# Encoder layers of a fused decoder kernel: the residual copy ahead of a PSUM take, the last take behind the gelus, two projections ahead of the first Hartley matmul

## The chip, the cores and the metric

The kernel runs on one core of a Trainium2 chip. The metric is the time of one execution on the device in microseconds (us). A core has TensorE (matmuls, written PE in profiles; its weight loads PEld), VectorE (DVE), ScalarE (ACT), GpSimd (POOL) and SyncE (SP, which issues the DMAs here). Each engine works off its own instructions in the order in which the program lists them; engines wait for one another on semaphores.

## The reference

The input x is [8, 128, 128] in float32: 1024 rows of 128. Six stages follow one another: a Performer layer, a cross attention, a mixture of experts, an attention block called L1_attn, a second cross attention and a second mixture. The change touches L1_attn alone, which is four layers (E = 128, 16 heads of 8) of this:

```python
def _attention(x, aw, ab, pw, pb):
    qkv = (x @ aw + ab).reshape(B, S, H, 3 * HD)
    q, k, v = jnp.split(qkv, 3, axis=-1)
    qk = _hamilton(_to_quaternion(q), _to_quaternion(k))
    qkv_p = _hamilton(qk, _to_quaternion(v))
    f = jnp.fft.fftn(qkv_p.astype(jnp.complex64), axes=(-3, -2))
    out = jnp.fft.ifftn(f * _spectral_filter(S), axes=(-3, -2)).real
    a = out[..., 0] * (1.0 + 0.1 * _modulation(S))
    return a.reshape(B, S, E) @ pw + pb
def _layer(x, p):
    x = x + _attention(_layernorm(x, ln1w, ln1b), aw, ab, pw, pb)
    h = _layernorm(x, ln2w, ln2b)
    h = jax.nn.gelu(h @ fw + fb, approximate=False) @ mw + mb
    return x + h
```

`_to_quaternion(x)` stacks x, its difference along the sequence, a roll along the heads, and cos(x). `_hamilton` multiplies two quaternions. Only component 0 of the result is used.

## The kernel before

The 1024 rows are two halves of 512 columns (4 blocks of 128). Four layers of two halves make 8 **units**; unit u is half u % 2 of layer u // 2. `steps(half_step)` runs nine steps, n = 0 to 8, on every engine; step n carries unit u = n in its attention half, unit o = n - 1 in its MLP half, and begins unit nx = n + 1. Either of the first two is missing at the ends (o at n = 0, u at n = 8), and nx is missing from n = 7 on. So two chains, of different units, are interleaved by hand in the order of each engine's instructions.

The chain of one unit, with the engine and the line of its instruction in the profile:

- `turn` (TensorE, L1573) transposes four blocks of `xhat`; `take_norm` (ScalarE, L1475) copies them out of PSUM as `l_xnT`.
- `project` (TensorE, L1590) makes six projections, numbered 0 to 5, in PSUM banks 1, 3, 2, 2, 1, 2. `take_q(u, n)` (ScalarE, L1483) takes projection n to SBUF as `l_q`; here it is called take n. Projections 3 and 5 wait until the bank that they share has been taken.
- `turns` (ScalarE, L1491 and L1493), `reduce` (TensorE, L1595) and `cosine` (ScalarE, L1498 and L1501, the second a Sin) make cos(x) for each of the three operands q, k, v, with its argument reduced.
- `differ` (VectorE, L1361) makes the differences, three for each unit.
- `hamilton` (VectorE, L1406) runs 17 products and sums, called products 1 to 17 here; product 13 waits for all six takes.
- `hartley` (TensorE, L1601) accumulates four matmuls in bank 7; they wait for products 13, 14, 16 and 17.
- `filtered` (VectorE, L1368) multiplies the result by the spectral filter as `l_z`, in two instructions.
- `bias`, `stream` and `out` (TensorE, L1607, L1613, L1619) sum bias, residual x and the projected attention in bank 4 (semaphore p_in).
- `statistics` (VectorE, L1343 to L1350) reads bank 4, GpSimd takes the reciprocal root of the variance (L1313), and **`keep`** (ScalarE, L1508) copies bank 4 to `l_x`, the residual of the MLP half (semaphore x1). It waits for p_in and for the statistics' first pass. `normalise` (VectorE, L1355) waits for both the root and x1, and writes `xhat`.
- `turn`, `take_norm`, `fc` (TensorE, L1630, banks 4, 5, 6, 4), `gelu` (ScalarE, L1514, four instructions) and `mproj` (TensorE, L1639, 128-column pieces in bank 7, semaphore y_in). The fourth block of `fc` waits for the first gelu, whose bank it uses again.
- Bank 7 is read by `statistics` of the next unit on that half, copied by a second `keep` (semaphore x2), and normalised again.

Each 128x512 float32 matmul appears in the profile as a pair of instructions, so "x2" is one matmul. `switch` (ScalarE, L1524) is a dummy activation of one element that makes ScalarE load the table of Gelu or of Sin ahead of need. `keep_warm` (TensorE, L66) runs matmuls whose result nobody reads.

In a step, VectorE's order is: differences 0 and 1, product 1, filter (o), product 2, statistics (o, bank 4), products 3 and 4, normalise (o), product 5, product 6, difference 2, products 7 to 9, statistics (o, bank 7), products 10 and 11, normalise (nx), products 12 to 17. TensorE's order is: Hartley 1 to 3 (o), reduce 0, out (o), projections 2 and 3, reduce 1, projections 4 and 5, bias and transposes (o), residual, fc, mproj, bias and residual (u), reduce 2, keep_warm, transposes (nx), Hartley 0 (u), projections 0 and 1 (nx). No DMA is issued inside the steps by any engine but SyncE, which issued its loads at the stage's start.

Of the kernel before, what the change touches and what calls it, by code (L numbers as in the profile page):

```python
# [1225 lines left out]
LW1, LB1, LW2, LB2, LQB, LFC = 0, 1, 2, 3, 4, 4 + NQ  # L1226
# [19 lines left out]
def stage_layers(nc, S, A):  # L1246
# [4 lines left out]
    with ExitStack() as c:  # L1251
# [27 lines left out]
        def first_norm(u):  # L1279
            return u if u < 2 else 2 * u - 1  # L1280

        def second_norm(u):
            return 2 * u + 2 if u < UNITS - 1 else 2 * u + 1
# [6 lines left out]
        with nc.Block() as block:  # L1290
# [174 lines left out]
            @block.scalar  # L1465
            def _(act):
                act.wait_ge(cst, 10)
                act.wait_ge(in_c, 64)
                act.wait_ge(wc_in, 1)
                act.activation(wc[:].rearrange("p l d -> p (l d)"), psum[:, 7], ACT.Copy).then_inc(wc_out, 1)  # L1470

                def take_norm(u, i, w, b):
                    h, l = u % 2, u // 2
                    act.wait_ge(N.turned, i + 1)
                    act.activation(xnT[:, h], psum[:, 0], ACT.Identity, scale=cols[:, l, w:w + 1], bias=cols[:, l, b:b + 1]  # L1475
                                   ).then_inc(N.xT, 1)

                def take_q(u, n):
                    h, l, c_ = u % 2, u // 2, ORDER[n]
                    act.wait_ge(q_in, u * NQ + n + 1)  # L1480
                    if n in X_AT and u >= 2:
                        act.wait_ge(ham, (u - 2) * STEPS + STEPS)
                    act.activation(Q[:, h, 2 * (c_ % 2), KQV[c_ // 2]], psum[:, Q_BANK[n]], ACT.Identity,  # L1483
                                   bias=cols[:, l, LQB + c_:LQB + c_ + 1]).then_inc(q_out, 1)

                def turns(u, n):
                    x, y = Q[:, u % 2, 0, KQV[n]], Q[:, u % 2, 3, KQV[n]]
                    act.wait_ge(q_out, u * NQ + X_AT[n] + 1)
                    if u >= 2:
                        act.wait_ge(ham, (u - 2) * STEPS + STEPS)  # L1490
                    act.activation(y, x, ACT.Identity, scale=float(0.5 / np.pi), bias=rnd[:, 0:1]).then_inc(rr, 1)  # L1491
                    act.wait_ge(rr, u * 3 + n + 1)
                    act.activation(y, y, ACT.Identity, bias=rnd[:, 1:2]).then_inc(kk, 1)  # L1493

                def cosine(u, n):
                    y, c_ = Q[:, u % 2, 3, KQV[n]], 2 * n
                    act.wait_ge(red, u * 3 + n + 1)
                    act.activation(y, psum[:, Q_BANK[X_AT[n]]], ACT.Abs, bias=cols[:, u // 2, LQB + c_:LQB + c_ + 1]  # L1498
                                   ).then_inc(absd, 1)
                    act.wait_ge(absd, u * 3 + n + 1)  # L1500
                    act.activation(y, y, ACT.Sin, scale=-1.0, bias=halfpi[:]).then_inc(cosd, 1)  # L1501

                def keep(u, i, bank, got, done):
                    x = xl[:, HB * (u % 2):HB * (u % 2) + HB]
                    act.wait_ge(got, u + 1)
                    if i is not None:
                        act.wait_ge(N.stats, i + 1)
                    act.activation(x, psum[:, bank].rearrange("p (b d) -> p b d", b=HB), ACT.Copy).then_inc(done, 1)  # L1508

                def gelu(u):  # L1510
                    h, l = u % 2, u // 2
                    for f in range(LFB):
                        act.wait_ge(h_in, u * LFB + f + 1)
                        act.activation(gT[:, h, f], psum[:, 4 + f % 3], ACT.Gelu, bias=cols[:, l, LFC + f:LFC + f + 1]  # L1514
                                       ).then_inc(g_out, 1)

                switched = [0]

                def switch(func):

                    if switched[0]:
                        act.wait_ge(tables, switched[0])
                    switched[0] += 1
                    act.activation(spare[:, 0:1], spare[:, 1:2], func).then_inc(tables, 1)  # L1524

                def begin(u):
                    take_norm(u, first_norm(u), LW1, LB1)
                    for n in range(2):
                        take_q(u, n)
                    turns(u, 0)  # L1530

                def half_step(u, o, nx):
                    if u is not None:
                        turns(u, 1)
                        cosine(u, 0)
                        take_q(u, 2)
                        take_q(u, 3)
                        cosine(u, 1)
                        take_q(u, 4)
                        take_q(u, 5)  # L1540
                    if o is not None:
                        keep(o, second_norm(o), 4, p_in, x1)
                        switch(ACT.Gelu)
                        take_norm(o, second_norm(o), LW2, LB2)
                        gelu(o)
                    if u is not None:
                        turns(u, 2)
                        if o is not None:
                            switch(ACT.Sin)
                    if o is not None:  # L1550
                        keep(o, None if nx is None else first_norm(nx), 7, y_in, x2)
                    if u is not None:
                        cosine(u, 2)
                    if nx is not None:
                        begin(nx)

                begin(0)
                steps(half_step)

            @block.tensor  # L1560
            def _(pe):
# [7 lines left out]
                def turn(u, hat):  # L1569
                    h = u % 2  # L1570
                    for k in range(HB):
                        pe.wait_ge(hat, u * HB + k + 1)
                        m = pe.transpose(psum[:, 0, k * P:(k + 1) * P], xhat[:, HB * h + k], ident[:])  # L1573
                    m.then_inc(N.turned, 1)

                def project(u, first, end):

                    h, l = u % 2, u // 2
                    pe.wait_ge(in_q[l], 16)
                    pe.wait_ge(N.xT, first_norm(u) + 1)  # L1580
                    for n in range(first, end):
                        if n in (0, 1) and u:
                            pe.wait_ge(absd, u * 3 - (0, 1)[n])
                        if n == 2 and u:
                            pe.wait_ge(q_out, u * NQ)
                        if n in (3, 5):
                            pe.wait_ge(q_out, u * NQ + R_AT[n // 2 - 1] + 1)
                        if n == 4:
                            pe.wait_ge(absd, u * 3 + 1)
                        pe.matmul(psum[:, Q_BANK[n]], wqkv[:, l, ORDER[n]], xnT[:, h], start=True, stop=True).then_inc(q_in, 1)  # L1590
# [52 lines left out]
                def half_step(u, o, nx):  # L1643
                    if o is not None:
                        hartley(o, 1, 4)
                    if u is not None:
                        reduce(u, 0)
                    if o is not None:
                        out(o)
                    if u is not None:  # L1650
                        project(u, 2, 4)
                        reduce(u, 1)
                        project(u, 4, NQ)
                    if o is not None:
                        bias(o, 1, 7)
                        turn(o, hat2)
                        pe.wait_ge(x1, o + 1)
                        stream(o, 7)
                        fc(o)
                        mproj(o)  # L1660
                    if u is not None:
                        bias(u, 0, 4)
                        if u >= 2:
                            pe.wait_ge(x2, u - 1)
                        stream(u, 4)
                        reduce(u, 2)
                    if nx is not None:
                        if o is not None:
                            keep_warm(pe, S, 0, WARM)
                        turn(nx, hat1)  # L1670
                    if u is not None:
                        if o is not None:
                            pe.wait_ge(x2, o + 1)
                        hartley(u, 0, 1)
                    if nx is not None:
                        project(nx, 0, 2)

                pe.wait_ge(wc_out, 1)
                pe.wait_ge(N0.hat, 2)
# [425 lines left out]
```

## Time and profile before

| | us |
|---|---|
| median of 3 runs | 707.49 |
| lowest, highest | 707.3, 708.85 |
| profiled execution, its time | 708.73 |
| profiled execution, its span on the core | 706.9 |
| encoder layers, from the first transposes to the last residual copy | about 387 to 649 |

A profile shows one execution. "Busy" is the time in which an engine runs instructions. In a list of groups or in the list in order of time, a bracket such as `[3.86 <-ACT l_x L1508]` gives the engine's idle time ahead of that instruction and what ended it. Ends of matmuls are modelled, and matmuls are pipelined: the next one of a run starts before the end shown of the one ahead of it.

### The profile page before, as it was taken

What the parts mean: (1) busy time and instruction counts of PE and PEld (TensorE: products, weight loads), DVE (VectorE), ACT (ScalarE), POOL (GpSimd) and SP (SyncE); (2) the same over time, 40 slices, a digit from 0 to 9 for tenths busy, and PEclk for the clock granted to TensorE, in tenths of its full rate; (3) what the DMA queues carried; (4) which work ended last, traced back from release to release, by engine and by line L of the source; (5) the groups of instructions that cost most, each with busy time, mean ns of one, the idle gap of its engine ahead of it and who ended that gap; (6) DMA issues with size and microseconds to landing.
All of it is one profiled execution on the core that took longest, in us unless ns stands there. A gap on an engine that the chain in (4) does not pass through costs nothing. (4 is left out here: it accounts for less than half of the span.)

```text
span 706.9 us, 9045 instructions
## 1 busy us (share of the span) xinstructions
PE 601.1 (85%) x3213; PEld 349.4 (49%) x3213; DVE 470.9 (67%) x1020; ACT 327.3 (46%) x515; POOL 95.9 (14%) x96
## 2 busy tenths in 40 slices
PE   4998899989598997899994869898998988987776
PEld 3343477766355554466664234343544434344435
DVE  2476465664748885444447587887979779782864
ACT  2333344544246552422220637576576666743640
POOL 1001222200165421000002000110101111001010
PEclk9999699999979999799997789999999999998655
DMA  9000000000030001301105000000000000000000
GB/s 307 7 0 0 1 1 2 1 2 0 1 90 2 1 2 28 137 17 30 30 0 149 28 0 1 0 1 1 0 1 0 1 0 1 0 0 1 1 0 31
DMA packets 11000, 15.50 MB, mean 22 GB/s; under 512 B 2768, under 2 KB 7760, under 8 KB 10704
## 3 DMA queue, kind: packets, MB, share of 16 engines
q1 hardware_dynamic: 10960, 14.97, 6.7%
q8 instruction: 24, 0.39, 0.2%
q14 instruction: 16, 0.13, 0.1%
HBM read 14.44 MB, written 0.52 MB: 21 GB/s over the span
## 5 line engine op out<-in xcount | busy, mean ns | idle before, releaser
L1590 PE MATMUL psum<-l_xnT,l_wqkv 128*128 128x512 f32 x96 | 52.8, 663 | 7.2 <-ACT l_q L1483 6.2
L1406 DVE TENSOR_TENSOR l_r<-l_r,l_t 128x1024 f32<-128x1024 f32 x48 | 57.1, 1218 | 0.1
L1313 POOL TENSOR_TENSOR rstd<-rstd,nhalf 128x4 f32<-128x4 f32 x16 | 25.0, 1563 | 229.1 <-DVE rstd L1350 229.1
L1406 DVE TENSOR_TENSOR l_t<-l_q 128x1024 f32<-128x1024 f32 (+1 forms) x32 | 55.4, 1751 | 0.4 <-ACT l_q L1483 0.4
L1483 ACT ACTIVATE l_q<-psum,l_cols 128x512 f32<-128x512 f32 x48 | 32.0, 682 | 43.7 <-PE psum L1590 43.7
L1078 ACT ACTIVATE m_sg<-psum 128x512 f32<-128x512 f32 x32 | 19.0, 597 | 59.4 <-PE psum L1176 59.4
L1112 DVE TENSOR_TENSOR m_fT<-m_sg,psum 128x512 f32<-128x512 f32 x32 | 21.9, 687 | 32.8 <-ACT m_sg L1078 32.8
L1355 DVE TENSOR_SCALAR xhat<-l_x,mv,rstd 128x128 f32<-128x128 f32 x64 | 17.8, 341 | 28.4 <-ACT l_x L1508 27.0
L1175 PE MATMUL psum<-xT,m_wg 128*128 128x512 f32 x64 | 34.7, 626 | 1.5 <-DVE m_fT L1112 1.5
L1590 PEld LDWEIGHTS psum<-l_xnT,l_wqkv 128*128 128x128 f32 x96 | 18.7, 208 | 32.5 <-issue 18.9
L1184 PEld LDWEIGHTS psum<-m_wd,m_fT 128*128 128x128 f32 x256 | 30.8, 192 | 6.7 <-issue 6.7
L862 DVE TENSOR_REDUCE x_max<-psum 128x4 f32<-128x512 f32 x32 | 21.9, 685 | 18.0 <-PE psum L969 18.0
L1176 PE MATMUL psum<-xT,m_wu 128*128 128x512 f32 x64 | 33.6, 607 | 0.0
L851 POOL TENSOR_TENSOR x_km<-x0kT,headmask 128x2048 f32<-128x2048 f32 x8 | 29.7, 3714 | 28.4 <-PE psum L969 26.9
L922 ACT ACTIVATE x_e<-x_e 128x512 f32<-128x512 f32 x32 | 20.2, 630 | 28.8 <-DVE x_e L864 28.8
L969 PE MATMUL psum<-x_km,x_qT 128*128 128x512 f32 x64 | 32.3, 594 | 0.9 <-issue 0.9
L1639 PEld LDWEIGHTS psum<-l_wm,l_g 128*128 128x128 f32 x256 | 29.8, 192 | 3.8 <-issue 3.8
L1184 PE MATMUL psum<-m_wd,m_fT 128*128 (+1 forms) x256 | 30.8, 275 | 0.0
L1630 PE MATMUL psum<-l_xnT,l_wf 128*128 128x512 f32 x64 | 30.1, 614 | 0.7
L1639 PE MATMUL psum<-l_wm,l_g 128*128 128x128 f32 x256 | 29.9, 275 | 0.0
L1514 ACT ACTIVATE l_g<-psum,l_cols 128x512 f32<-128x512 f32 x32 | 22.0, 687 | 15.7 <-PE psum L1630 15.7
L1595 PE MATMUL psum<-l_q,l_minus_turn 128*128 128x512 f32 x48 | 25.6, 616 | 2.2 <-ACT l_q L1493 2.1
(263 smaller groups left out, 1276.7 us busy)
## 6 DMA issues: line engine op xcount, KB each, us to landing
l_wqkv<-in_lwqkv_dram SPq DMA_DIRECT2D x4, 384.0 KB, 5.2
m_wg<-in_mwg_dram SPq DMA_DIRECT2D x8, 128.0 KB, 2.3
m_wu<-in_mwu_dram SPq DMA_DIRECT2D x8, 128.0 KB, 2.4
m_wd<-in_mwd_dram SPq DMA_DIRECT2D x1, 1024.0 KB, 7.0
l_wf<-in_lwf_dram SPq DMA_DIRECT2D x4, 256.0 KB, 5.5
l_wm<-in_lwm_dram SPq DMA_DIRECT2D x1, 1024.0 KB, 7.5
xres<-in_x_dram SPq DMA_DIRECT2D x1, 512.0 KB, 3.8
p_wkT<-in_pwkT_dram SPq DMA_DIRECT2D x1, 512.0 KB, 4.2
```

The lines of the kernel that those rows point to most:

```text
L851: pool.tensor_tensor(km[:, n % 2], kT[:, None, n * P:(n + 1) * P].broadcast_to([P, XH, P]), S.headmask[:, :, None].broadcast_to([P, XH, P] ...
L969: pe.matmul(psum[:, k], qT[:, n * P:(n + 1) * P], km[:, j, k * XHC:(k + 1) * XHC].rearrange("p h n -> p (h n)"), start=True, stop=True).th ...
L1175: pe.matmul(psum[:, h], wg[:, j, fb * P:(fb + 1) * P], xT[:, h * HALF:(h + 1) * HALF], start=True, stop=True)
L1176: pe.matmul(psum[:, 2 + h], wu[:, j, fb * P:(fb + 1) * P], xT[:, h * HALF:(h + 1) * HALF], start=True, stop=True).then_inc(gu, 1)
L1184: m = pe.matmul(psum[:, 4 + 2 * j + h, q * P:(q + 1) * P], fT[:, j, 2 * fb + h, q * P:(q + 1) * P], wd[:, one(e * MFB + fb), :].rearrange( ...
L1313: pool.tensor_tensor(S.rstd[:, h], S.rstd[:, h], S.nhalf[:, 0:HB], ALU.pow).then_inc(N.rstd, 1)
L1406: dve.tensor_tensor(out, x, y, op).then_inc(ham, 1)
L1483: act.activation(Q[:, h, 2 * (c_ % 2), KQV[c_ // 2]], psum[:, Q_BANK[n]], ACT.Identity, bias=cols[:, l, LQB + c_:LQB + c_ + 1]).then_inc(q ...
L1590: pe.matmul(psum[:, Q_BANK[n]], wqkv[:, l, ORDER[n]], xnT[:, h], start=True, stop=True).then_inc(q_in, 1)
L1595: pe.matmul(psum[:, Q_BANK[X_AT[n]]], turn_[:], Q[:, u % 2, 3, KQV[n]], start=False, stop=True, skip_group_check=True).then_inc(red, 1)
L1630: pe.matmul(psum[:, 4 + f % 3], wf[:, l, f * P:(f + 1) * P], xnT[:, h], start=True, stop=True).then_inc(h_in, 1)
L1639: m = pe.matmul(psum[:, 7, k * P:(k + 1) * P], gT[:, h, f, k * P:(k + 1) * P], wm[:, l * LFB + f], start=False, stop=(f == LFB - 1 and k = ...
```

## The change

ScalarE: the first `keep` of unit o moves from behind take 5 to between take 2 and take 3. Take 5 moves from in front of the `keep` to behind the four gelus. `take_norm` of the second layer norm moves in front of the dummy activation that loads the Gelu table. TensorE: projections 0 and 1 of unit nx move in front of the first Hartley matmul of unit u, and of the wait for x2 that precedes that matmul. No instruction is added or removed, and no wait of an instruction changes.

```diff
@@ -1534,16 +1534,18 @@
                         turns(u, 1)
                         cosine(u, 0)
                         take_q(u, 2)
+                    if o is not None:
+                        keep(o, second_norm(o), 4, p_in, x1)
+                    if u is not None:
                         take_q(u, 3)
                         cosine(u, 1)
                         take_q(u, 4)
-                        take_q(u, 5)
                     if o is not None:
-                        keep(o, second_norm(o), 4, p_in, x1)
+                        take_norm(o, second_norm(o), LW2, LB2)
                         switch(ACT.Gelu)
-                        take_norm(o, second_norm(o), LW2, LB2)
                         gelu(o)
                     if u is not None:
+                        take_q(u, 5)
                         turns(u, 2)
                         if o is not None:
                             switch(ACT.Sin)
@@ -1668,12 +1670,12 @@
                         if o is not None:
                             keep_warm(pe, S, 0, WARM)
                         turn(nx, hat1)
+                    if nx is not None:
+                        project(nx, 0, 2)
                     if u is not None:
                         if o is not None:
                             pe.wait_ge(x2, o + 1)
                         hartley(u, 0, 1)
-                    if nx is not None:
-                        project(nx, 0, 2)
```

## Rows read from the trace of the kernel before

**Rows 1.** The page's first part: busy us, share of the span, instructions of each engine.

```profile
PE 601.1 (85%) x3213; PEld 349.4 (49%) x3213; DVE 470.9 (67%) x1020; ACT 327.3 (46%) x515; POOL 95.9 (14%) x96
```

**Rows 2.** Sums by window: stretch and length, busy (instructions) by engine, clock, DMA, GB/s.

```profile
422.36:605.69 183.33, 163.02 (x565) 82.64 (x564) 156.35 (x288) 122.69 (x180) 20.47 (x12) 1.00 0.00 1
```

**Rows 3.** Waits of VectorE, 414 to 640 us: total, times, longest.

```profile
DVE xhat L1355 <- ACT l_x L1508: 27.0, 7, 3.9
```

**Rows 4.** VectorE in order of time, one step: start, us, instruction, idle time before.

```profile
480.88 1.42 DVE L1361 TENSOR_TENSOR l_q<-l_q 128x508 f32<-128x508 f32 x2
...
483.47 0.76 DVE L1368 TENSOR_TENSOR l_z<-psum,l_filt 128x256 f32<-128x256 f32 x2
...
486.80 1.29 DVE L1406 TENSOR_TENSOR l_r<-l_q 128x512 f32<-128x512 f32 x2
491.96 1.11 DVE L1355 TENSOR_SCALAR xhat<-l_x,mv,rstd 128x128 f32<-128x128 f32 x4 [3.86 <-ACT l_x L1508]
...
499.19 2.28 DVE L1406 TENSOR_TENSOR l_t<-l_q 128x2048 f32<-128x2048 f32 x1
501.70 0.89 DVE L1343 BATCH_NORM_STATS2 stats<-psum 128x6 f32<-128x128 f32 x4 [0.22 <-PE psum L1639]
```

**Rows 5.** GpSimd in order of time, the same step.

```profile
486.86 1.50 POOL L1313 TENSOR_TENSOR rstd<-rstd,nhalf 128x4 f32<-128x4 f32 x1 [12.21 <-DVE rstd L1350]
```

**Rows 6.** ScalarE in order of time, the same step.

```profile
486.08 0.69 ACT L1483 ACTIVATE l_q<-psum,l_cols 128x512 f32<-128x512 f32 x1 [0.31 <-PE psum L1590]
487.99 0.69 ACT L1483 ACTIVATE l_q<-psum,l_cols 128x512 f32<-128x512 f32 x1 [1.22 <-PE psum L1590]
...
491.33 0.59 ACT L1508 ACTIVATE l_x<-psum 128x512 f32<-128x512 f32 x1
491.94 1.28 ACT L1524 ACT_TABLE_LOAD   x1
...
493.49 0.78 ACT L1475 ACTIVATE l_xnT<-psum,l_cols 128x512 f32<-128x512 f32 x1
495.55 0.69 ACT L1514 ACTIVATE l_g<-psum,l_cols 128x512 f32<-128x512 f32 x1 [1.28 <-PE psum L1630]
...
502.68 0.60 ACT L1508 ACTIVATE l_x<-psum 128x512 f32<-128x512 f32 x1 [0.99 <-DVE stats L1343]
```

**Rows 7.** TensorE's matmuls in order of time, the same step.

```profile
486.82 1.12 PE L1590 MATMUL psum<-l_xnT,l_wqkv 128*128 128x512 f32 x2 [0.78 <-ACT l_q L1483]
...
490.45 1.12 PE L1607 MATMUL psum<-l_rows,ones 1*128 1x512 f32 x2
492.36 1.10 PE L1573 MATMUL psum<-ident,xhat 128*128 128x128 f32 x4 [0.78 <-DVE xhat L1355]
...
494.42 3.67 PE L1630 MATMUL psum<-l_xnT,l_wf 128*128 128x512 f32 x8
```

**Rows 8.** TensorE's matmuls in order of time, end of step 0 and start of step 1.

```profile
407.46 0.60 PE L1573 MATMUL psum<-ident,xhat 128*128 128x128 f32 x4
414.04 2.08 PE L1601 MATMUL psum<-l_r,l_hart 128*128 128x512 f32 x2 [5.97 <-DVE l_r L1406]
415.90 3.62 PE L1590 MATMUL psum<-l_xnT,l_wqkv 128*128 128x512 f32 x4
419.32 3.01 PE L1601 MATMUL psum<-l_r,l_hneg 128*128 128x512 f32 x6
```

**Rows 9.** ScalarE in order of time, end of step 0.

```profile
409.01 0.76 ACT L1475 ACTIVATE l_xnT<-psum,l_cols 128x512 f32<-128x512 f32 x1
```

**Rows 10.** VectorE in order of time, end of step 0 and start of step 1.

```profile
415.75 1.29 DVE L1406 TENSOR_TENSOR l_r<-l_r,l_q 128x512 f32<-128x512 f32 x2
...
422.36 0.76 DVE L1368 TENSOR_TENSOR l_z<-psum,l_filt 128x256 f32<-128x256 f32 x2 [0.26 <-PE psum L1601]
```

**Rows 11.** Sums by window, columns as in rows 2, 414 to 419 us.

```profile
414.00:419.00 5.00, 4.96 (x6) 2.19 (x7) 3.43 (x5) 0.69 (x1) 0.00 (x0) 0.50 0.00 0
```

**Rows 12.** VectorE in order of time, the filter of the last unit (n = 8).

```profile
632.60 0.76 DVE L1368 TENSOR_TENSOR l_z<-psum,l_filt 128x256 f32<-128x256 f32 x2 [1.48 <-PE psum L1601]
```

## The prediction

> **What bounds the kernel now.** I read the page's first part, then the sums by window over the encoder layers, then VectorE's waits there, then one step on each engine in order of time. The page shows TensorE busy for 85% of the span and VectorE for 67% [rows 1], but that is a mean over stages. The edit lies in the encoder layers. Call F the start of the filter product of a step (L1368): from the first F, 422.36 [rows 10], to the one at 605.69, six periods take 183.33 us, 30.55 each, and VectorE is busy for 156.35 of them with TensorE granted its full 2.4 GHz throughout [rows 2]. So VectorE has 27 us of idle time there in 183, and its waits say where: `xhat` (the second layer norm's normalisation) waits for ScalarE's `l_x` (the residual copy `keep`) 7 times, 27.0 us in all, 3.9 the longest [rows 3]. That is once for each step with both a unit `u` in its attention half and a unit `o` in its MLP half (n = 1 to 7).
>
> One step in order of time shows why. F is 483.47; VectorE finishes its third and fourth product at 486.80 + 1.29 = 488.09 and then stands until 491.96 [rows 4]. GpSimd's reciprocal root, also needed, is there at 486.86 + 1.50 = 488.36 [rows 5]. The copy is what is late: it runs at 491.33 to 491.92, behind takes 3, 4, 5 and a cosine in ScalarE's order, although ScalarE had idle time of 1.22 us ahead of take 3 at 487.99 [rows 6], and its inputs (the projection and the statistics, whose result starts the root at 486.86) were complete. TensorE waits too: its bias pair starts at 490.45, its transposes at 492.36 with 0.78 put down to `xhat` [rows 7].
>
> **Part 1: the copy in front of take 3.** It needs only p_in and the first pass of the statistics. Take 2 ends at 486.08 + 0.69 = 486.77, the copy takes 0.59, so it is done at 487.4, inside the 1.22 us gap [rows 6]: take 3 keeps its 487.99 and nobody behind it is delayed. Its cost is nothing as long as that gap is there; if it closed, takes 3 and 4 would slip by 0.6 at most. The normalisation then starts when the root is there, 488.36 plus about 0.1, so 488.45: 3.5 us earlier, and products 5 to 9 follow 3.5 us earlier.
>
> **What is late next.** The following work of VectorE is the statistics of the MLP's output (`stats` from bank 7, 501.70), which before waited 0.22 for TensorE [rows 4]. Product 9 will now end at 499.19 + 2.28 - 3.5 = 498.0, and the question is when TensorE has the output. TensorE's queue in front of it is: projection 3 at 486.82, a reduction, projections 4 and 5, the bias at 490.45, four transposes, the residual, eight pieces of the first MLP matmul at 494.42, then the second MLP matmul [rows 7]. From 486.82 to the bias it is full and nothing there moves. After the bias pair the next piece can start one pair's pitch later, about 0.97 (the eight pieces in 3.67 have a pitch of (3.67 - 0.59) / 7 = 0.44, the first of a group 0.54): 491.42, where the transposes waited until 492.36. That is 0.94 gained. With all four `xhat` there (488.45 + 1.11 = 489.6), four transposes take 0.60 as in the one place where nothing held them [rows 8], not 1.10 [rows 7]: 0.50 gained. Together 1.44. ScalarE's take_norm moves from 493.49 to 492.05, the first MLP matmul from 494.42 to 492.98 (the residual pair between ends its pitch at 492.8), and everything to the output's statistics with it.
>
> **Part 2: take_norm in front of the Gelu table, take 5 behind the gelus.** Before, the table load (1.28) and its dummy (0.2) lay under the wait for the transposes [rows 6]. Now they follow take_norm: 492.05 + 0.78 + 1.5 = 494.33 for the first gelu, where its input is there at 495.55 - 1.44 = 494.11. The first gelu is 0.2 late. TensorE's fourth column block needs that gelu's bank at 492.98 + 0.54 + 5 x 0.44 = 495.7, and the gelu ends at 495.02; the second MLP matmul needs it later still. So the cost is nothing, under a cover of 0.7 us. Take 5 now runs after the fourth gelu (492.98 + 1.13 + 3 x 0.86 + 0.69, about 497.4), to 498.0; who waits for it is product 13, after the second normalisation, at 507 in the old frame, so 7 us of cover. Queued behind it: the turns of the third operand (1.4), the Sin table (1.5), to 500.9, then the second copy, which waits for the statistics anyway, at 502.68 - 1.5 = 501.2 [rows 6]. Cover 0.3; a loss of up to 0.5 here would still be hidden since the root on GpSimd is the later input of the next normalisation.
>
> *The table load, by page and by row.* The row shows the load at 491.94, 0.02 after the copy ended, and take_norm's start 1.55 after it [rows 6]. The Trainium skill, page "ScalarE: Activation LUTs", section "What ACT_TABLE_LOAD costs", gives about 1.28 us and a drain of about 1.38 on top, 2.66 for a switch. No drain shows in this row; by the page's figure the first gelu would come 1.4 later. I take the row. What a late gelu would do is a rival below.
>
> **Part 3: projections 0 and 1 in front of the first Hartley matmul.** In a steady step the Hartley chain (4 pairs, 0.87 each at 2.4 GHz) waits for product 13, the two projections do not. Moving them up removes TensorE's idle time before that matmul and ends the chain about 0.9 us earlier; but the filter product comes behind two differences and product 1 on VectorE, which start at 480.88 and end at 483.47 without a gap [rows 4]. So it gains nothing there, except that the reduction is out of the way of `out`: 0 to 0.15 a step, I take 0.06. It delays the first Hartley matmul, whose chain ends about 0.75 before it is needed. **Per steady step: 1.44 + 0.06 = 1.5**, six periods: **9.0 us** (bounds 1.3 and 1.9: 7.8 to 11.4).
>
> Where Part 3 counts is the step from unit 0 to unit 1. TensorE's transposes end there at 408.1 [rows 8], `xnT` is ready at 409.01 + 0.76 = 409.77 [rows 9], but both projections stand behind the Hartley matmul until 415.90; TensorE is idle for 5.97 us, and its clock is then granted at 0.50, 1.2 GHz, from 414 to 419 [rows 8, 11]. VectorE ends unit 0 at 415.75 + 1.29 = 417.04 and filters only at 422.36 [rows 10]. With the projections at 409.9, takes 0 and 1 are done by 413 and the differences start at 417.04; with the 2.59 us from 480.88 to 483.47 [rows 4], VectorE could filter at 419.7, a gain of 2.66. The Hartley matmul must be ready too. At 2.4 GHz its third pair starts when product 16 is there, 416.5, and the fourth ends at 418.5: no limit. At 1.2 GHz a pair takes 1.71 (two in 415.90 to 419.32 [rows 8]): 414.04 + 1.86 + 2 x 1.71 + 0.9 = 420.2, a gain of about 2.0 (with the reduction then in the way of `out`, 1.8). Which clock holds is open: the idle stretch is broken by 1.8 us of matmuls. I take 2.3, between the two, with bounds **1.8 and 2.66**.
>
> The Trainium skill, page "TensorE: Matmul & The Clock Gate", section "Part 1: The HAM clock gate", says that activity releases the throttle and idleness restores it; the fall after the 5.97 us agrees. By it the projections would make 2.66 the likelier end, 0.4 us more than I take.
>
> **The last step with both units (n = 7)** has no next unit, so no statistics of the output stand in VectorE's order. Nothing catches its 3.5 us: products 10 to 17, the Hartley chain and the filter at 632.60 (which waited for TensorE [rows 12]) follow. TensorE's own order (output, bias, residual, reduction) frees it about when product 13 is there. I take **3.5** (3.2 to 3.7). In n = 8 the table load is hidden behind the first MLP matmul: 0.
>
> **Sum:** 9.0 + 2.3 + 3.5 = 14.8 us (12.8 to 17.8). The profiled execution had a span of 706.9 and a time of 708.73; it becomes 693.9. The median of the runs, 707.49, is 1.2 lower, so **692.7**. The later stages, partly at 1.2 GHz, start at another moment; I allow 1 us either way.
>
> **Rivals.**
> A: the output is ready in time and nothing stops VectorE again: 3.5 in six steps plus 5.8 = 26.8, **680.7**. For it: VectorE is busy for only 26.06 of each 30.55 [rows 2]. Against it: TensorE's queue above, which has only 1.44 to give. 4%.
> B: the table switch becomes the bound. With 1.4 us more between take_norm and the first gelu, that gelu ends at 496.4 and the fourth block waits 0.7 to 0.9: 0.9 a step back, 5.4 in all, **698.1**. Against it: the row of the load. 6%.
> C: the transposes cannot start at 491.42, because TensorE's ends are modelled and the bias pair ends later than shown; the steady steps gain nothing and 5.8 stay, **701.7**. 5%.
> D, slower: the moved projections leave TensorE's idle time in another place (between transposes and take_norm, and before `out`), and the clock falls there as it did after 408. One such fall lasts about 5 us or more (414 to 419 [rows 11]) and costs half of it or a little over, 3.4. In each of six steps that is 20.4: 692.7 + 20.4 = **713.1**. It decides from the fifth fall on. Against it: steady steps with a gap of 1.7 us kept 1.00 [rows 2], and the stage gets denser. 3%.
> E: the change doesn't do what it says, since the new wait takes back all and the first step gains nothing: **707.5**. 2%.
>
> **How the numbers follow.** The forecast has 80%, its own range is 689 to 696.3 (14.8 between 12.8 and 17.8, with the 1 us of the later stages). To leave out no more than 2 in 10 the range reaches to B: 688.8 to 698.2. About 0.2% (1.4 us) is what a measurement of this kernel can tell from no change. Faster by more: forecast, A, B and C, 95%; within: E, 2%; slower: D, 3%.
>
> **What would show it.** The period from F to F becomes 29.05. VectorE's waits of `xhat` for `l_x` vanish; `xhat` waits about 0.4 for GpSimd instead; `stats` waits for the second MLP matmul (L1639) 2.2 us in each of six steps, 13 in all. Four transposes of the second norm take 0.60 and stand right behind the bias. The first gelu starts 1.5 after take_norm's end. Between unit 0 and 1 the filter is 1.8 to 2.7 earlier. It is wrong if `stats` does not wait (A), if the gelus hold the fourth block (B), if TensorE stays idle ahead of the transposes (C), or if the clock is under 1.00 in the steady steps (D).

## The result and the profile after

The changed kernel takes 687.77 us (median of 4 runs, 687.63 to 688.12) against 707.39 for the kernel before on the same chip: a ratio of 0.9718, 95% interval 0.9703 to 0.9734, faster. In a repetition, 689.58 (5 runs, 687.94 to 689.85), ratio 0.9737 (0.9721 to 0.9754). The forecast was 692.7 with a range from 688.8 to 698.2, so the direction was right, the gain of 14.8 was too small by about 5, and the time lies 1.0 under the range. The repetition lies inside it.

VectorE's waits over the encoder layers, 405 to 630 us of the changed kernel (columns as in rows 3):

```profile
DVE stats L1343 <- PE psum L1641: 14.5, 6, 2.4
DVE xhat L1355 <- POOL rstd L1313: 3.8, 8, 1.2
DVE l_z L1368 <- PE psum L1603: 1.4, 1, 1.4
```

The wait of [rows 3], 27.0 us for the residual copy, is gone. In its place `stats` waits for TensorE's second MLP matmul, six times, 14.5 us in all. The forecast had said 2.2 for each and 13 in all, and 0.4 for GpSimd (0.37 in the step shown below).

The six periods from the first filter product to the seventh, and the 5 us in which the Hartley chain of unit 0 runs (sums by window):

```profile
417.56:591.10 173.54, 161.35 (x565) 81.68 (x564) 155.00 (x289) 122.36 (x180) 20.04 (x12) 1.00 0.00 1
412.00:417.00 5.00, 4.22 (x9) 1.73 (x10) 4.97 (x8) 1.51 (x3) 0.00 (x0) 1.00 0.00 0
```

The first answers to [rows 2]: 173.54 / 6 = 28.92 in place of 30.55. The second answers to [rows 11]: TensorE is granted 2.4 GHz where it had 1.2.

One step of the changed kernel in order of time, VectorE:

```profile
475.41 0.75 DVE L1368 TENSOR_TENSOR l_z<-psum,l_filt 128x256 f32<-128x256 f32 x2
...
480.32 1.11 DVE L1355 TENSOR_SCALAR xhat<-l_x,mv,rstd 128x128 f32<-128x128 f32 x4 [0.37 <-POOL rstd L1313]
...
492.25 0.89 DVE L1343 BATCH_NORM_STATS2 stats<-psum 128x6 f32<-128x128 f32 x4 [2.41 <-PE psum L1641]
...
502.00 1.28 DVE L1361 TENSOR_TENSOR l_q<-l_q 128x508 f32<-128x508 f32 x2
503.19 1.22 DVE L1406 TENSOR_TENSOR l_r<-l_q 128x1024 f32<-128x1024 f32 x1
504.33 0.75 DVE L1368 TENSOR_TENSOR l_z<-psum,l_filt 128x256 f32<-128x256 f32 x2
```

ScalarE and TensorE in the same step:

```profile
478.52 0.59 ACT L1508 ACTIVATE l_x<-psum 128x512 f32<-128x512 f32 x1
479.84 0.69 ACT L1483 ACTIVATE l_q<-psum,l_cols 128x512 f32<-128x512 f32 x1 [0.73 <-PE psum L1592]
...
484.05 0.78 ACT L1475 ACTIVATE l_xnT<-psum,l_cols 128x512 f32<-128x512 f32 x1 [1.34 <-PE psum L1575]
484.85 1.28 ACT L1524 ACT_TABLE_LOAD   x1
486.14 0.20 ACT L1524 ACTIVATE l_spare<-l_spare 128x1 f32<-128x1 f32 x1
486.25 1.40 ACT L1514 ACTIVATE l_g<-psum,l_cols 128x512 f32<-128x512 f32 x2
```

```profile
475.88 1.16 PE L1621 MATMUL psum<-l_wc,l_z 128*128 128x128 f32 x8 [0.20 <-DVE l_z L1368]
...
478.68 1.12 PE L1592 MATMUL psum<-l_xnT,l_wqkv 128*128 128x512 f32 x2 [0.78 <-ACT l_q L1483]
...
482.31 1.12 PE L1609 MATMUL psum<-l_rows,ones 1*128 1x512 f32 x2
483.36 0.66 PE L1575 MATMUL psum<-ident,xhat 128*128 128x128 f32 x4
...
484.97 3.67 PE L1632 MATMUL psum<-l_xnT,l_wf 128*128 128x512 f32 x8
```

Counted from the filter product F = 475.41, the copy starts at 3.11, inside ScalarE's gap (0.73 of it are left ahead of take 3), the normalisation at 4.91 (forecast 4.98), the transposes stand behind the bias and take 0.66, the first MLP matmul starts at 9.56 (forecast 9.51), the first gelu 1.4 after take_norm's end, and the statistics at 16.84 (forecast 501.70 - 1.44 - 483.47 = 16.79). The Gelu table's load costs 1.28 and the dummy activation follows it after 0.01. The Trainium skill, page "ScalarE: Activation LUTs", section "What ACT_TABLE_LOAD costs", gives a drain of about 1.38 on top of the load; this step shows none, as the one before the change showed none.

Both kernels and every kernel below can be cut at the same places. "Start" runs from the copy `l_wc` that opens the encoder layers to the first filter product, "period" from filter to filter (mean of the six), "last period" from the seventh filter to the eighth, "close" from there to the last sum of the layers, "tail" from that sum through the two last stages to the end. All from the one profiled execution of each, in us; the time is the median of its runs. The e, b and d kernels are those of the experiments below.

| kernel | start | period | last period | close | tail | time |
|---|---|---|---|---|---|---|
| before | 36.15 | 30.55 | 26.90 | 16.11 | 58.24 | 707.39 |
| changed | 33.09 | 28.92 | 23.33 | 15.82 | 55.86 | 687.77 |
| changed, again | 33.08 | 28.92 | 23.33 | 15.86 | 55.84 | 689.58 |
| e1 ScalarE part alone | 36.22 | 29.26 | 23.42 | 16.69 | 56.05 | 694.56 |
| e2 TensorE part alone | 33.10 | 30.22 | 26.82 | 16.13 | 56.06 | 701.52 |
| e3 copy alone on ScalarE | 33.09 | 29.57 | 23.89 | 17.10 | 56.75 | 694.51 |
| e4 e1 and warm matmuls | 33.29 | 29.26 | 23.42 | 16.10 | 56.45 | 691.23 |
| d1 changed, one product more | 33.09 | 28.92 | 23.33 | 16.95 | 55.74 | 690.06 |
| d2 changed, two more | 33.08 | 28.92 | 23.33 | 18.13 | 59.32 | 693.79 |
| d3 before, one product more | 36.15 | 30.55 | 26.90 | 17.25 | 55.92 | 706.96 |
| b1 early bias | 33.14 | 27.92 | 23.33 | 17.07 | 56.75 | 681.97 |
| b2 and projection 5 late | 33.14 | 27.68 | 26.86 | 16.11 | 58.27 | 684.85 |
| b3 and take_norm first | 33.14 | 27.12 | 23.32 | 16.08 | 55.90 | 679.20 |

(e2's period leaves out one of 31.44, of which more below.) In front of the layers all kernels are the same, yet these executions reach `l_wc` at 384.0 to 386.2. The profiled execution of the changed kernel got there at 384.5, that of the kernel before at 386.2: 1.7 of the difference between these two spans is no effect of the change. The repetition got there at 386.2 too, so it is the fair partner: 706.9 - 687.8 = 19.1 us, made of 3.07 in the start, 6 x 1.64 = 9.8 in the periods, 3.57 in the last period, 0.25 in the close and 2.4 in the tail.

The tail is the least certain of these. The profiled execution of the kernel before, 708.73, is 1.3 above its median, and no other execution of it has a profile. The parts ahead of the tail sum to 16.7; the medians differ by 19.6 in the first comparison and by 17.8 in the second (707.40 and 689.58), which leaves 2.9 and 1.1 for the tail and for what lies ahead of the layers.

### The profile page after: what moved, and what is told of

It reads as the page before. It is cut to its first block and busy times, and to the rows that moved or that the text cites. A ratio compares the mean times of both kernels' runs of the same rounds, so it can differ in the third digit from the quotient of the medians.

```text
span 686.1 us, 9045 instructions
## 1 busy us (share of the span) xinstructions
PE 591.5 (86%) x3213; PEld 341.8 (50%) x3213; DVE 469.4 (68%) x1020; ACT 326.8 (48%) x515; POOL 95.5 (14%) x96
## 5 line engine op out<-in xcount | busy, mean ns | idle before, releaser
L1592 PE MATMUL psum<-l_xnT,l_wqkv 128*128 128x512 f32 x96 | 51.6, 649 | 14.5 <-ACT l_q L1483 6.2
L1483 ACT ACTIVATE l_q<-psum,l_cols 128x512 f32<-128x512 f32 x48 | 32.8, 683 | 26.0 <-PE psum L1592 26.0
L851 POOL TENSOR_TENSOR x_km<-x0kT,headmask 128x2048 f32<-128x2048 f32 x8 | 29.7, 3716 | 28.3 <-PE psum L969 26.8
L1498 ACT ACTIVATE l_q<-psum,l_cols 128x512 f32<-128x512 f32 x24 | 16.5, 687 | 22.9 <-PE psum L1597 22.9
L248 DVE TENSOR_REDUCE p_diag<-p_sq 128x16 f32<-128x1024 f32 x8 | 9.8, 1220 | 25.1 <-ACT p_sq L318 25.1
## 6 DMA issues: line engine op xcount, KB each, us to landing
l_wqkv<-in_lwqkv_dram SPq DMA_DIRECT2D x4, 384.0 KB, 5.1
```

Source lines behind the costliest of these rows:

```text
L851: pool.tensor_tensor(km[:, n % 2], kT[:, None, n * P:(n + 1) * P].broadcast_to([P, XH, P]), S.headmask[:, :, None].broadcast_to([P, XH, P] ...
```

## The experiments

**Which part carries what.** e1 has the first hunk of the diff alone, e2 the second alone.

> The ScalarE part alone; TensorE's order as before. My theory: the six steady periods (filter to filter) are about 29.1 (the same TensorE queue sets them), the last step keeps its 3.5, and what is lost against the changed kernel is the step from unit 0 to unit 1 (3.05) and 0.1 to 0.25 a steady step: 691 to 692.5. Rival, that the projections in front of the Hartley matmul carry the steady gain too: periods of 29.5 or more, 694 or more.

> The TensorE part alone; ScalarE's order as before. My theory: only the step from unit 0 to unit 1 gains (3.0), steady periods 30.3 to 30.55: 703 to 704.4. Rival, that the steady steps gain by it alone: periods under 30.2 and a time under 702.

e1 took 694.56 (693.79 to 695.47, ratio 0.9812, 0.9787 to 0.9838) with periods of 29.26; e2 took 701.52 (700.53 to 702.88, ratio 0.9918, 0.9893 to 0.9943) with periods of 30.22. So ScalarE's part gains 1.29 a step and TensorE's part 0.33, and 1.62 is what both give together: they add. ScalarE's part carries most, as I had said, but TensorE's part gains five times the 0.06 that I gave it. Neither time lies in what I expected, e1 by 2 above it, e2 by 1.5 below it; e2 took less than the 702 that I had set for the rival, and its periods are at the edge of the rival's 30.2. The table shows that e1's close is 0.9 longer than the changed kernel's and e2's tail 2.2 shorter than the kernel's before.

Where the 0.33 is can be read on VectorE ahead of the same filter product, with take 1 on ScalarE and the end of the Hartley chain on TensorE; first e1, then e2:

```profile
535.86 1.42 DVE L1361 TENSOR_TENSOR l_q<-l_q 128x508 f32<-128x508 f32 x2
537.20 1.22 DVE L1406 TENSOR_TENSOR l_r<-l_q 128x1024 f32<-128x1024 f32 x1
538.45 0.42 DVE L1368 TENSOR_TENSOR l_z<-psum,l_filt 128x256 f32<-128x256 f32 x1
...
535.88 0.69 ACT L1483 ACTIVATE l_q<-psum,l_cols 128x512 f32<-128x512 f32 x1 [0.17 <-PE psum L1592]
...
535.67 2.74 PE L1603 MATMUL psum<-l_r,l_hneg 128*128 128x512 f32 x6
```

```profile
535.75 1.28 DVE L1361 TENSOR_TENSOR l_q<-l_q 128x508 f32<-128x508 f32 x2
536.95 1.22 DVE L1406 TENSOR_TENSOR l_r<-l_q 128x1024 f32<-128x1024 f32 x1
538.08 0.42 DVE L1368 TENSOR_TENSOR l_z<-psum,l_filt 128x256 f32<-128x256 f32 x1
...
534.10 0.69 ACT L1483 ACTIVATE l_q<-psum,l_cols 128x512 f32<-128x512 f32 x1 [0.17 <-PE psum L1590]
...
534.76 2.74 PE L1601 MATMUL psum<-l_r,l_hneg 128*128 128x512 f32 x6
```

From the first difference to the filter it is 2.59 in e1, as in [rows 4], and 2.33 in e2. The instructions are as long; the second difference and the filter start 0.14 and 0.12 sooner. In both kernels VectorE shows no wait there. What differs is the inputs. In e1 take 1 ends at 536.57 and the second difference starts at 536.60; the Hartley chain ends at 538.41 and the filter starts at 538.45. In e2 both end 0.5 us or more ahead. So e1 has two waits of 0.14 and 0.12 for these inputs that the profile doesn't list as idle time. The remaining 0.07 is put down to `out`, which no longer stands behind the reduction: 0.47 after the filter's start in place of 0.66, and then held by the second half of `l_z`.

One period of e2, 31.44, holds a fall of the clock, as the sums of the period and of 1.4 us in it show:

```profile
538.08:569.52 31.44, 28.76 (x95) 14.47 (x94) 25.83 (x50) 20.52 (x30) 3.34 (x2) 0.95 0.00 1
547.80:549.20 1.40, 1.40 (x4) 0.60 (x4) 1.40 (x2) 0.95 (x2) 0.00 (x0) 0.50 0.00 0
```

`stats` waits 1.44 in it in place of 0.22, and the period is 1.22 longer. Ahead of the fall TensorE had stood 0.79 for `xhat`, as in e2's other five periods, which kept 1.00. So what rival D of the prediction feared can happen in a steady step, at 1.22 and not at 3.4; the changed kernel's two profiled executions have none.

**The order of take_norm, the table and take 5.**

```diff
                         take_q(u, 4)
+                        take_q(u, 5)
                     if o is not None:
-                        take_norm(o, second_norm(o), LW2, LB2)
                         switch(ACT.Gelu)
+                        take_norm(o, second_norm(o), LW2, LB2)
                         gelu(o)
                     if u is not None:
-                        take_q(u, 5)
                         turns(u, 2)
```

> The changed kernel, but take 5 and the Gelu table's load stay in front of take_norm; only the residual copy has moved on ScalarE. My theory: take_norm then waits for the load, ends 0.8 later in each of six steady steps, and TensorE's MLP matmuls with it: periods 29.7, time 692 to 693. Rival, that the copy alone carries all of ScalarE's gain (the table load hidden as before): 687.8.

Measured: periods of 29.57, a little under the 29.7 expected, and 694.51 us (693.77 to 695.04), above the 692 to 693 expected; its close is 1.3 and its tail 0.9 longer than the changed kernel's. ScalarE in e3:

```profile
483.88 1.25 ACT L1483 ACTIVATE l_q<-psum,l_cols 128x512 f32<-128x512 f32 x2
485.14 1.28 ACT L1524 ACT_TABLE_LOAD   x1
486.44 0.20 ACT L1524 ACTIVATE l_spare<-l_spare 128x1 f32<-128x1 f32 x1
486.55 0.76 ACT L1475 ACTIVATE l_xnT<-psum,l_cols 128x512 f32<-128x512 f32 x1
```

take_norm stands directly behind takes 4 and 5 and the table, no longer behind a wait for the transposes (1.34 in the changed kernel). It starts 9.31 after the filter product at 477.24, in the changed kernel 8.64. Moving the copy alone, with TensorE's part, gains 0.65 a step over e2 (30.22 - 29.57); take_norm and take 5 gain another 0.65 (29.57 - 28.92), 3.9 in six. The rival, that the copy carries it all, falls. No run has only one of the last two moves. By an estimate from these rows either would do nearly all of it. Takes 4 and 5 end 7.89 after the filter product, before take_norm's 8.64, so take 5 alone would not hold it up; and with take 5 (about 0.6) out of the way, load and dummy would let take_norm start at about 8.7.

**The clock between unit 0 and unit 1.** e4 is e1 with filler on TensorE:

```diff
                         turn(nx, hat1)
+                        if o is None:
+                            keep_warm(pe, S, 5, 6)
                     if u is not None:
```

> The ScalarE part alone, and in step 0 six idle matmuls (5.2 us, nobody reads them) fill TensorE's wait for product 13, behind which the projections still stand. If the clock is what the first step gains by: granted 1.00 there, the filter of unit 0 comes 2.5 to 2.9 earlier than without them, and the time is 688.5 to 690. If the order is: as the ScalarE part alone, 691 or more.

TensorE in e1 in order of time, and the sums of its 5 us window:

```profile
413.02 2.08 PE L1603 MATMUL psum<-l_r,l_hart 128*128 128x512 f32 x2 [5.91 <-DVE l_r L1406]
414.88 3.62 PE L1592 MATMUL psum<-l_xnT,l_wqkv 128*128 128x512 f32 x4
418.30 3.07 PE L1603 MATMUL psum<-l_r,l_hneg 128*128 128x512 f32 x6
```

```profile
413.00:418.00 5.00, 4.98 (x6) 2.18 (x7) 3.44 (x5) 0.69 (x1) 0.00 (x0) 0.50 0.00 0
```

The same place in e4:

```profile
413.74 1.12 PE L1603 MATMUL psum<-l_r,l_hart 128*128 128x512 f32 x2 [0.85 <-DVE l_r L1406]
414.70 1.88 PE L1592 MATMUL psum<-l_xnT,l_wqkv 128*128 128x512 f32 x4
416.42 2.74 PE L1603 MATMUL psum<-l_r,l_hneg 128*128 128x512 f32 x6
```

```profile
412.00:417.00 5.00, 4.15 (x11) 1.65 (x10) 4.83 (x7) 1.07 (x2) 0.00 (x0) 1.00 0.00 0
```

With the projections still behind the Hartley matmul, and TensorE only kept busy, the start falls from 36.22 to 33.29; the changed kernel has 33.09. The clock alone is worth 2.9 there, the order a further 0.2 once it holds. What the order would give with the clock left at 1.2 GHz no run shows. The time, 691.23 (689.89 to 694.1), is above the 688.5 to 690 that I expected, and by the time alone the rival's "691 or more" would be met; it is the start, 2.9 earlier, and the granted clock that decide, and the time is still 3.3 under e1's.

**The last two stages.** They hold no changed line, and the changed kernel's tail is 2.4 shorter. d1, d2 and d3 add instructions whose result nobody reads, ahead of the last sum:

```diff
                 dve.wait_ge(x2, UNITS)
+                dve.tensor_tensor(T[:, 0, 0:2], T[:, 1, 0:2], T[:, 2, 0:2], ALU.mult)
```

d1 is the changed kernel with it, d2 with two such, d3 the kernel before with one.

> The changed kernel as it is, once more. If its two last stages are short because of the moment at which they begin, a repetition shows them short again (55.9 from the last sum of the encoder layers to the end) and a time of 687.3 to 688.3. If that was chance of one execution, stretches up to 58 and times spread over 2 us or more.

> The changed kernel with one product on VectorE (1.2 us, its result is read by nobody) between the last residual copy and the last sum of the encoder layers, so that the two stages behind them start 1.2 later. My theory: those stages take longer or shorter by up to 2 us with the moment at which they begin, because the clock's falls and rises meet other work; their two stretches (sum to first result of the last stage 45.1, from there to the end 10.8 in the changed kernel) change and the time does not move by 1.2. Rival, that they always take the same: time +1.2, 689.0, both stretches as they were.

> The same with two products, 2.4 us. My theory: the stretch from the first result of the last stage to the end becomes 12.4 to 12.6, as in the kernel before, or the other one longer by 0.6, and the time is 1 or more off +2.4. Rival: time +2.4, 690.2, both stretches as they were.

> The kernel before with one more product on VectorE (1.2 us, read by nobody) ahead of the last sum of the encoder layers. My theory: its last two stages then begin 1.2 later against the clock's falls, between where the changed kernel (55.9) and the changed kernel with one product (55.7) have theirs, and take 55.7 to 56.1 in place of 58.2: the time falls by about 1.2 although work was added, to 705.8 to 706.8. Rival, that the stretch does not depend on it: 58.2 and +1.2, 708.8.

The repetition has the short tail again, 55.84; its time of 689.58 is above what I expected, with the 1.8 later `l_wc` seen above. d1 keeps the tail (55.74), against my theory and as its rival had it, and its close is longer by the product alone (1.1); its median is 2.3 above the first one of the changed kernel and 0.5 above the repetition's. d2's tail is 59.32: 2.4 us of work cost 6.0 in the median (693.79 against 687.77) or 4.2 against the repetition. d3 has 55.92 in place of 58.24: with a product more its profiled execution is 1.2 us shorter, 707.53 against 708.73, and the median of 12 runs 706.96 against 707.40 (ratio 0.9987, 0.9972 to 1.0002), just above the 705.8 to 706.8 expected: no measurable loss for added work, and no proven gain either.

The last stage's matmuls in order of time and the sums of 8 us around them show where the time goes. Before:

```profile
693.84 3.76 PE L1964 MATMUL psum<-r_we,xT 128*128 128x128 f32 x16
...
697.72 3.10 PE L1970 MATMUL psum<-r_r,ones 128*128 128x56 f32 x14
```

```profile
692.70:700.70 8.00, 8.00 (x40) 8.00 (x39) 3.54 (x12) 0.26 (x1) 0.00 (x0) 0.51 0.00 1
```

The changed kernel:

```profile
674.85 2.03 PE L1966 MATMUL psum<-r_we,xT 128*128 128x128 f32 x16
...
678.30 1.68 PE L1972 MATMUL psum<-r_r,ones 128*128 128x56 f32 x14
```

```profile
674.26:682.26 8.00, 4.57 (x39) 4.29 (x38) 5.60 (x21) 0.26 (x1) 0.00 (x0) 0.92 0.00 1
```

And d3, in order of time:

```profile
694.34 2.03 PE L1965 MATMUL psum<-r_we,xT 128*128 128x128 f32 x16
...
697.94 1.68 PE L1971 MATMUL psum<-r_r,ones 128*128 128x56 f32 x14
```

The same matmuls run at 1.2 GHz in the one and at 2.4 GHz in the other two, 3.76 against 2.03 and 3.10 against 1.68. d3 got this by 1.2 us of added work; the two profiled executions of the changed kernel have it too. b2 below, with other periods altogether, shows the tail and close of the kernel before again, 58.27 and 16.11. So the tail, 55.7 to 59.3 over these kernels, goes with where the clock falls in the last stage. What sets that place stays open. It is not the moment in the span: d1 and d2 reach the last sum at 632.95 and 632.83 and have tails of 55.74 and 59.32, while the changed kernel and its repetition reach it at 630.26 and 632.00 and have 55.86 and 55.84. Nothing in the change aims at the short tail; that part of its gain is luck, and b2 lost it again. The close goes with the clock as well: 16.69 to 17.10 in e1, e3 and b1 with 0.80 granted in it, 15.8 to 16.1 in the changed kernel, e4 and the kernel before with 0.89.

**A version that beats both.** If TensorE's queue from projection 3 to the output sets the period, work taken out of it must shorten the period. b1:

```diff
                     if u is not None:
-                        project(u, 2, 4)
+                        project(u, 2, 3)
+                    if o is not None:
+                        bias(o, 1, 7)
+                    if u is not None:
+                        project(u, 3, 4)
                         reduce(u, 1)
                         project(u, 4, NQ)
                     if o is not None:
-                        bias(o, 1, 7)
                         turn(o, hat2)
```

> The changed kernel with the second bias pair issued between projections 2 and 3, where TensorE stands 0.8 for take 2. My theory, that TensorE's queue from projection 3 to the end of the second MLP matmul sets the period: it loses the 1.05 of the bias pair there, periods 27.9 to 28.1, VectorE's wait for the output falls from 2.4 to 1.4 or 1.5, time 682 +- 2. Rival, that VectorE's own work or the takes set it: periods stay at 28.9, time 687.8.

Periods 27.92, 681.97 us (680.27 to 685.64, ratio 0.9642, 0.9596 to 0.9688), and the waits of VectorE:

```profile
DVE stats L1343 <- PE psum L1641: 8.5, 6, 1.4
```

All three as expected. b2 also issues projection 5 after reduction 2, takes it after the third cosine, and runs one matmul of `keep_warm` in place of two (WARM is 1):

> As the kernel with the early bias, and projection 5 and its take run at the end of the step in place of one of the two warming matmuls. By the same theory the queue loses another 0.87: periods 27.0 to 27.3, VectorE's wait for the output 0.5 to 0.7, time 677 +- 2. Rival, that take 5 then holds up product 13 or the next take_norm: periods as with the early bias alone or longer.

Periods only 27.68, the last period 26.86, and 684.85 us (683.79 to 687.58) where 677 was expected: slower than b1. Two things stand in the rows. On TensorE the first MLP matmul waits for take_norm:

```profile
482.19 3.67 PE L1632 MATMUL psum<-l_xnT,l_wf 128*128 128x512 f32 x8 [0.71 <-ACT l_xnT L1475]
```

because ScalarE was at take 4; and in the waits of VectorE product 13 of unit 7 stands for the late take 5:

```profile
DVE stats L1343 <- PE psum L1641: 7.0, 6, 1.2
...
DVE l_r L1406 <- ACT l_q L1483: 2.6, 1, 2.6
```

The rest of the last period's 3.5 goes with the clock, 0.94 in it against 1.00 in b1: the filter waits 2.5 for the Hartley chain in place of 1.5. The rival was half right, for unit 7. b3 puts the second take_norm in front of take 4 and leaves unit 7 its projection 5 where it was; unit 7's take 5 stands directly behind take 4, in front of the Gelu table, and not behind the gelus as the expectation says:

> As the kernel with projection 5 late, but the second take_norm stands in front of take 4 on ScalarE, and unit 7 keeps its projection 5 and take 5 where the changed kernel has them. My theory, that take_norm waited 0.6 for take 4 there: periods 27.0 to 27.2, the last step 23.3 again, VectorE's wait for the output 0.5 to 0.7, time 677 +- 2.5. Rival, that take 4 now holds up the third difference or the Gelu table the MLP matmul: periods 27.7 or more.

Periods 27.12, last period 23.32, 679.20 us (677.39 to 680.23, ratio 0.9594, 0.9573 to 0.9615), and

```profile
DVE stats L1343 <- PE psum L1646: 3.8, 6, 0.6
```

This is the fastest version, 1.2% under the changed kernel (687.77) and 1.5% under its repetition (689.58), and as expected.

## Why the prediction was right and wrong

**The mechanism was right.** The 27 us wait went, the next thing late was the MLP output, by the 1.44 that TensorE's order could give and not by 3.5 (rival A, 680.7, fell: `stats` waits 14.5), the table's load delayed nothing (rival B fell), the transposes moved up behind the bias (C fell), and the steady steps kept 1.00 (D fell, though e2 shows one such fall of the clock). e1 gives 1.29 for the 1.44; the bias pair is followed after 1.05, not the 0.97 that I took from the pitch of another group, and the transposes took 0.66 for 0.60, 0.14 together.

**Part 3 in a steady step was mis-sized.** "So it gains nothing there, except that the reduction is out of the way of `out`: 0 to 0.15 a step, I take 0.06" failed: 0.33. I took "without a gap" in VectorE's rows to mean that nothing could be gained; but the pair of differences took 1.42 there, with take 1 just done, and takes 1.28 where take 1 is early. In six periods that is 1.6 us more; with the 0.15 less from ScalarE's part, 9.8 for 9.0.

**The step from unit 0 to unit 1** was given 2.3 between two clocks, with 2.66 as its upper bound, and gained 3.07. e4 shows that the clock alone gives 2.93. The upper end, 2.66, was the right case and still 0.4 short, 0.26 of which is the same quicker passage on VectorE. The Trainium skill, page "TensorE: Matmul & The Clock Gate", section "Part 1: The HAM clock gate", says that activity releases the throttle; the trace agrees, 1.00 granted from 412 to 417 us where [rows 11] has 0.50.

**The last period** was given 3.5, measured 3.57.

**The later stages** are the term that put the time outside the range. "I allow 1 us either way" was a guess without a row: between the profiled executions the close and tail gained 2.65. The other parts, 16.5, are less than the 17.8 that the range allowed them. The last stage's matmuls ran at 1.2 GHz in the kernel before and at 2.4 in the changed one. The stretch at 1.2 GHz of [rows 11] costs 2.9 us, as e4 shows, so one such stretch more or less is no matter of 1 us. With tails of 55.7 to 59.3 in these kernels the bounds should have been 3 us on either side. The miss is small and partly luck: the repetition's median lies inside the range. The sum: 0.8 (start) + 0.8 (six periods) + 0.1 (last period) + 2.6 (close and tail) = 4.3, and with 14.8 that is the 19.1 between the spans of the kernel before and of the repetition; the remaining 0.5 to the medians of the first comparison is within what a repetition of the same kernel moves (687.77 and 689.58).

**The range's own sum** had a slip. 707.49 less 12.8 to 17.8, with 1 us either way, is 688.7 to 695.7, not 689 to 696.3. Neither form holds 687.77.

## What to carry to other kernels

When a wait is removed from the engine that bounds a loop, sum up the queue of the engine that comes next: what it can give (its idle time, less what follows at its pitch) is the gain; here the new wait was foretold within 0.2 us (2.2 for 2.41). Look in the same pass for what else stands in that queue and could fill the next gap, as the bias pair did here for another 1.0 a step. And where a single core's TensorE changes its clock several times in a run, a change ahead of those places can move the time by 2 to 3 us either way (tails of 55.7 to 59.3 here): put that into the range, and compare versions by stages. Lay the ends of an instruction's inputs beside its start, too: an engine that shows no idle time can still be waiting by 0.1 us each time.

## What the runs showed of the hardware that was not expected

- A wait of VectorE of 0.12 to 0.14 us shows as no idle time. The second difference starts 0.60 after the first, which takes 0.68, where its input was there well before (e2), and 0.74 after it where take 1 has just ended (e1); 2.59 against 2.33 us for two differences and a product.
- An added instruction of 1.2 us can cost nothing: the kernel before with one more product has a tail of 55.92 in place of 58.24 in its profiled execution, and a median of 706.96 against 707.40. Two more in the changed kernel cost 3.5 beyond their own length in the tail.
- Filling 5.9 us of TensorE's idle time with 5.3 us of matmuls that nobody reads (`keep_warm` in e4) gained 2.9 us, more than the order of the real work did (0.2).
- The clock fell to 0.50 in one of six like periods of e2 and cost 1.22 us there; the other five kept 1.00.
